# Audio tower on eight cores: another order of the front, another place for the compact M, and both values of a unit in one slot

## What was changed

The calls of the front stand in another order on all engines: the turns of x and of z, the deviations, the splits, the Gram matrices and their masked copies come sooner relative to the feature products, the mixing factors later; two fills stand ahead of `turn_z(1)`. The compact M goes to a PSUM bank of its own and is formed between the first and the second G product instead of behind the first mixed tile. Piece 1 of M, which equals piece 0, is copied by ScalarE instead of being cut again by VectorE. Two fills fewer stand ahead of the wide M, two more ahead of G1, and those behind G3 are laid out anew. In the slots, the values of both elements of a unit are formed in slot 2 and in slot 10, where before element 0 came two slots sooner. What is computed stays the same.

```diff
@@ front_tensor: TensorE
                 conv(0)
                 turn_x(1)
                 keep_busy(3, 3)
+                turn_x(2)
                 conv(1)
-                turn_x(2)
                 turn_x(3)
-                keep_busy(2, 3)
                 conv(2)
                 turn_z(0)
                 conv(3)
+                keep_busy(2, 0)
                 turn_z(1)
                 project(0)
                 project(1)
                 grams(0)
                 project_q(0, T_Q1)
                 turn_z(2)
+                grams(1)
                 project_q(1, T_Q2)
-                grams(1)
-                project_q(0, T_Q3)
                 turn_z(3)
                 project(2)
-                project_q(2, T_K1)
+                project_q(0, T_Q3)
                 project(3)
                 grams(2)
+                project_q(2, T_K1)
+                grams(3)
                 project_q(0, T_K2)
-                grams(3)
-                project_q(3, T_K3)
+                project_q(0, T_K3)
                 gather()
@@ front_scalar: ScalarE (qk_weights is cut in two: high_wqk and high_bias)
-                qk_weights()
+                high_wqk()
+                keep_x(2)
                 deviation(0)
-                keep_x(2)
+                high_bias()
                 keep_x(3)
                 deviation(1)
+                split_z(0)
                 high_weights(Q_COLS)
-                split_z(0)
+                split_z(1)
                 high_weights(KV_COLS)
-                mixing_roots()
-                split_z(1)
                 deviation(2)
                 keep_qk(0)
+                keep_qk(1)
+                mixing_roots()
                 deviation(3)
-                keep_qk(1)
-                keep_q1()
                 split_z(2)
                 split_z(3)
+                keep_q1()
                 keep_qk(2)
+                keep_qk(3)
                 keep_k1()
-                keep_qk(3)
@@ front_gpsimd: GpSimd
                 center(1)
-                scale_factors()
                 norm(1)
...
                 center(3)
+                norm(3)
+                scale_factors()
                 twin_factor()
-                norm(3)
                 mixing_products()
@@ front_vector: VectorE
                 features(0)
+                signs(2)
                 moment_sums(0)
-                signs(2)
+                signs(3)
                 mean_variance(0)
-                signs(3)
+                features(1)
                 inverse(0)
-                features(1)
-                low_bias()
                 moment_sums(1)
                 mean_variance(1)
                 features(2)
+                inverse(1)
+                low_bias()
+                split_z(0)
                 moment_sums(2)
-                inverse(1)
+                mean_variance(2)
+                split_z(1)
                 features(3)
-                split_z(0)
-                mean_variance(2)
                 moment_sums(3)
-                split_z(1)
+                inverse(2)
                 mean_variance(3)
-                inverse(2)
+                own_blocks(0)
+                inverse(3)
                 inverses()
-                inverse(3)
-                own_blocks(0)
-                product(T_Q2)
                 split_z(2)
                 own_blocks(1)
+                split_z(3)
+                product(T_Q2)
                 product(T_Q3)
-                split_z(3)
+                own_blocks(2)
                 shift()
-                own_blocks(2)
+                own_blocks(3)
                 product(T_K2)
-                own_blocks(3)
                 product(T_K3)
@@ PSUM banks (GATHER_BANK 4 becomes 6)
-        FIRST_BANKS = {T_Q1: 4, T_Q2: 0, T_Q3: 5, T_K1: 1, T_K2: 6, T_K3: 2, T_V: 3, T_G1: 3, T_G2: 0, T_G3: 1}
-        FIRST_PARTS = {2: SIDE, 3: O_BANK, 4: T_BANK}
+        FIRST_BANKS = {T_Q1: 4, T_Q2: 0, T_Q3: 5, T_K1: 1, T_K2: 4, T_K3: 5, T_V: 3, T_G1: 3, T_G2: 0, T_G3: 1}
+        FIRST_PARTS = {2: SIDE, 3: T_BANK, 4: M_BANK}
+        COMPACT_BANK = O_BANK
+        PIECES_OF = {T_G1: 2, T_G2: 6, T_G3: 10}
@@ slot: TensorE
-                        if s in (0, 2) and not first:
-                            values(2 * p - 1, S - 3, 1, s // 2, 1 - par)
-                        if s in (8, 10):
-                            values(2 * p, S - 3, 0, (s - 8) // 2, par)
+                        if s == 2 and not first:
+                            for b in range(2):
+                                values(2 * p - 1, S - 3, 1, b, 1 - par)
+                        if s == 10:
+                            for b in range(2):
+                                values(2 * p, S - 3, 0, b, par)
@@ prologue: TensorE (G products wait for PIECES_OF[k] pieces and for two twins)
                         pe.wait_ge(b_step, SIGNED)
-                        keep_busy(6, FILL_BANK)
+                        keep_busy(4, FILL_BANK)
                         pe.wait_ge(rest_free, RESTS_TAKEN[R_WALL + 2])
-                        m_products(2 * H, ident[0:BH, 0:2 * H], wide_ready)
-                        for k in (T_G1, T_G2, T_G3):
-                            if k == T_G3:
-                                pe.wait_ge(rest_free, RESTS_TAKEN[R_Y])
-                            product(k)
-                        keep_busy(4, M_BANK)
-                        pe.wait_ge(mixed_ready, 1)
-                        m_products(B, bmask[0:BH, 0:B], m_ready)
-                        pe.wait_ge(mixed_ready, 2)
+                        m_products(M_BANK, 2 * H, ident[0:BH, 0:2 * H], wide_ready)
                         keep_busy(2, FILL_BANK)
+                        product(T_G1)
+                        pe.wait_ge(rest_free, RESTS_TAKEN[-1])
+                        m_products(COMPACT_BANK, B, bmask[0:BH, 0:B], m_ready)
+                        product(T_G2)
+                        product(T_G3)
+                        pe.wait_ge(side_free, PROLOGUE.index(T_G2) + 1)
+                        keep_busy(5, FILL_BANK)
+                        for n in range(FT):
+                            pe.wait_ge(mixed_ready, n + 1)
+                            keep_busy(2, FILL_BANK)
                         difference(0)
@@ prologue: ScalarE
                             scaled(0, n, 0)
-                        act.wait_ge(rest_free, RESTS_TAKEN[-1])
-                        scaled(0, 3, 0)
+                        for n, (m, rows) in enumerate(((mbh, 128), (mbl, C))):
+                            act.wait_ge(piece_ready, n + 1)
+                            nc.scalar.copy(m[0:rows, :, 1], m[0:rows, :, 0].bitcast(F32)).then_inc(twin_ready, 1)
                         feature(PROLOGUE.index(T_G1), T_G1, 0, 0)
                         act.wait_ge(side_free, PROLOGUE.index(T_G1) + 1)
+                        scaled(0, 3, 0)
+                        act.wait_ge(m_ready, 1)
+                        nc.scalar.copy(mch[:] ..., ps[:, COMPACT_BANK, 0:12 * B] ...).then_inc(mch_ready, 1)
+                        act.wait_ge(piece_ready, PIECES_OF[T_G3])
                         scaled(0, 4, 0)
                         for n in range(TILES):
                             high(n)
-                            if n == 2:
-                                act.wait_ge(m_ready, 1)
-                                nc.scalar.copy(mch[:] ..., ps[:, M_BANK, 0:12 * B] ...).then_inc(mch_ready, 1)
...
@@ grassmann and prologue: VectorE
-                        for n in range(6):
+                        for k, n in enumerate((0, 2, 3, 4, 5)):
...
                         for n in range(FT + 1):
                             mixed(0, n, 0)
-
+                        low_compact()
                         mixed(0, FT + 1, 0)
                         low(0, 2, 0)
-                        low_compact()
```

More of the change, by code:

```diff
@@ L150, in audio_tower @@
             sem("inverse_ready"), sem("mixing_step"), sem("shift_ready"), sem("mix_ready"))
-        GATHER_BANK, TOPS_BANK, M_BANK, O_BANK = 4, 7, 2, 6
+        GATHER_BANK, TOPS_BANK, M_BANK, O_BANK = 6, 7, 2, 6
         packed["wall"] = oT[:].rearrange("p a b n -> p (a b n)")[:, PW:PW + 2 * (E + E * C)]
@@ L395, in keep_x, with high_wqk, high_bias @@
                                          ACT.Copy, scale=4.0).then_inc(xs_ready, 1)
-                def qk_weights():
+                def high_wqk():
                     act.wait_ge(loaded["weights"], 16)
                     nc.scalar.copy(wqkh[:], cst["wqk"]).then_inc(act_hi, 1)
+                def high_bias():
                     nc.scalar.copy(qkb[:], cst["qk_bias"][0:Y_LOW + 1]).then_inc(act_hi, 1)
@@ L814, in audio_tower @@
                 sem("mcl_ready"))
-            difference_ready = sem("difference_ready")
+            difference_ready, twin_ready = sem("difference_ready"), sem("twin_ready")
             qs_high, piece_ready = sem("qs_high"), sem("piece_ready")
@@ L992, in feature @@
```

(34 more changed lines are left out.)

## The program it belongs to

```python
def _L0_attn_ref(x, w_qkv, b_qkv, w_proj, ...):
    qkv = (x @ w_qkv.T + b_qkv).reshape(b, n, 3, h, hd).transpose(2, 0, 3, 1, 4)
    q, k, v = (qkv[0], qkv[1], qkv[2])
    qgr, _ = jnp.linalg.qr(q)
    kgr, _ = jnp.linalg.qr(k)
    attn_grass = jnp.einsum('bhnd,bhmd->bhnm', qgr, kgr) ** 2 * grassman_scale
    dots = jnp.einsum('bhnd,bhmd->bhnm', q, k)
    a = jnp.concatenate([dots * scale, dots ** 2 * riem_scale, attn_grass], axis=1)
    a = (a - bn_mean[:, None, None]) * inv + bn_beta[:, None, None]
    a = jnp.einsum('oc,bcnm->bonm', conv_w, a) + conv_b[None, :, None, None]
    a = jax.nn.softmax(a, axis=-1)
    out = jnp.einsum('bhnm,bhmd->bhnd', a, v)
    return out.transpose(0, 2, 1, 3).reshape(b, n, c) @ w_proj.T + b_proj
...
h = _L0_tok_ref(x, ...)                    # sign(x) conv sign(kernel), batch norm: (64, 248, 64)
h = h + _L0_attn_ref(_layernorm(h), ...)
h = h + _L0_ffn_ref(_layernorm(h), ...)    # gelu layer, softmax gate, the best expert of 8
```

## The kernel as it stood

| | |
|---|---|
| time, median of 2 runs | 314.35 us (314.32 to 314.38) |
| the profiled execution: its time; span of its slowest core | 314.31 us; 312.5 us |
| spans of the 8 cores | 308.8 to 312.5 us |
| busy: TensorE, VectorE, ScalarE, GpSimd | 292.0, 259.8, 218.6, 185.9 us |
| the chain that ended last, by engine | TensorE 60%, VectorE 18%, issue 8%, GpSimd 7%, ScalarE 3%, DMA 3% |

### Its profile

One profiled execution on the slowest core, in us unless ns is written; L12 is line 12 of the kernel. 1 busy time (PEld: TensorE's weight loads), 2 busy tenths in 40 slices (PEclk: granted clock), 3 DMA queues, 4 the chain that ended last, 5 costly groups with the idle time before them and its releaser, 6 DMA issues.

```text
span 312.5 us, 6873 instructions; the slowest of 8 cores (308.8 to 312.5 us)
## 1 busy us (share of the span) xinstructions
PE 292.0 (93%) x2538; PEld 257.5 (82%) x2538; DVE 259.8 (83%) x597; ACT 218.6 (70%) x445; POOL 185.9 (59%) x231
## 2 busy tenths in 40 slices
PE   7889998997999999999999989999999999899990
PEld 2678666686989978998997889899899999699990
DVE  2646884899999999899999999999999773578885
ACT  2556655768687888787778778687787768937440
POOL 7391000677566787855677766567575454257895
PEclk9979588999999999999999999999999999999996
DMA  7733000000000000000000000000000000000002
GB/s 165 250 68 67 2 0 2 0 3 0 2 0 2 2 1 3 0 2 0 2 0 3 0 3 2 1 2 1 2 0 2 3 0 0 2 3 0 2 8 57
DMA packets 6517, 5.19 MB, mean 17 GB/s; under 512 B 4589, under 2 KB 5973, under 8 KB 6485
## 3 DMA queue, kind: packets, MB, share of 16 engines
q1 hardware_dynamic: 5753, 4.19, 5.3%
q10 hardware_dynamic: 732, 0.58, 0.8%
HBM read 3.24 MB, written 0.51 MB: 12 GB/s over the span
## 4 chain that ended last, share of the span: by engine, by line
PE 60%; DVE 18%; issue 8%; POOL 7%; ACT 3%; DMA 3%; ACTq 0%; DVEq 0%; POOLq 0%
PE ps L1059 24%; PE ps L982 6%; PE ps L1074 6%; DVE fx L1775 5%; POOL Fl L1578 5%; PE ps L1089 4%; DVE Fh L1784 4%; PE ps L1154 3%; DMA kconv<-in_kconv 3%; DVE nmax L1874 2%; PE ps L1012 2%; PE ps L1006 1%; PE ps L979 1%; ACT prob L1360 1%; PE ps L1007 1%
## 5 line engine op out<-in xcount | busy, mean ns | idle before, releaser
L1578 POOL TENSOR_TENSOR Fl<-fx,Fh 128x496 fp32r<-128x496 f32 x79 | 100.8, 1281 | 73.6 <-DVE Fh L1784 63.4
L1059 PE MATMUL ps<-fkh,Fh 128*124 128x248 f32 x384 | 71.0, 293 | 0.4 <-DVE Fh L1784 0.4
L1775 DVE SCALAR_TENSOR_TENSOR fx<-fg,mix,ps 128x496 f32<-128x496 f32 x96 | 68.8, 720 | 0.9 <-ACT ps L1296 0.6
L1059 PE MATMUL ps<-fkh,Fl 128*124 128x248 f32 x384 | 65.6, 279 | 2.7 <-POOL Fl L1578 2.5
L1296 ACT ACTIVATE ps<-fq,mix 128x496 f32<-128x496 f32 x96 | 65.3, 683 | 1.2 <-DVE fx L1775 1.1
L1059 PE MATMUL ps<-fkl,Fh 128*124 128x248 f32 x384 | 64.8, 277 | 0.0
L1360 ACT ACTIVATE prob<-ps,nmax 124x248 f32<-124x248 f32 x128 | 52.7, 465 | 12.1 <-DVE nmax L1874 11.9
L1059 PEld LDWEIGHTS ps<-fkh,Fl 128*124 128x124 f32 x384 | 53.0, 185 | 4.3 <-POOL Fl L1578 3.7
L1369 ACT COPY probT<-ps 124x496 f32<-124x496 f32 x62 | 35.6, 574 | 29.5 <-PE ps L1074 29.0
L1059 PEld LDWEIGHTS ps<-fkh,Fh 128*124 128x124 f32 x384 | 53.7, 186 | 2.8 <-DVE Fh L1784 1.2
L1784 DVE CAST Fh<-fx 128x496 fp32r<-128x496 f32 x90 | 55.2, 613 | 0.0
(11 more groups left out here) (269 smaller groups left out, 511.6 us busy)
## 6 DMA issues: line engine op xcount, KB each, us to landing
xt<-in_x SPq DMA_DIRECT2D x3, 224.0 KB, 7.0
late<-in_late SPq DMA_DIRECT2D x1, 644.0 KB, 10.4
oT<-in_wall SPq DMA_DIRECT2D x1, 520.0 KB, 11.0
zs<-zh SPq DMA_DIRECT2D x8, 62.0 KB, 2.1
zs<-zl SPq DMA_DIRECT2D x8, 62.0 KB, 2.1
out_dram<-h_all SPq DMA_DIRECT2D x4, 112.0 KB
wf<-in_wf SPq DMA_DIRECT2D x1, 416.0 KB, 9.3
weights<-in_weights SPq DMA_DIRECT2D x1, 256.0 KB, 8.2
```

Source lines behind the costliest of these rows:

```text
L1059: mm = pe.matmul(dst, F_[:, u % 2, o, ft, b * N + t * NT:b * N + (t + 1) * NT], k_[:, par, ft, b * N:(b + 1) * N], start=n == 0, stop=n == ...
L1578: gp.tensor_tensor(Fl[:, u % 2, o, ft, :], fx[:, k % 4], Fh[:, u % 2, o, ft, :].bitcast(F32), ALU.subtract).then_inc(lo_ready[True], 1)
L1775: nv.scalar_tensor_tensor(out=fx[:, k % 4], in0=fg[:, (par + shift) % 2, ft, :], scalar=mix[:, 1, ft, head:head + 1], in1=part(n), op0=ALU ...
```

## A guess before measuring

TensorE was taken as busy nearly throughout the slots, so the gain lay in the serial stretch before them: -2.8 - 0.5 + 0.5 - 0.5 - 0.3 = -3.6 us, giving 310.8 us, 8 in 10 between 308.3 and 313.3.

## Measured

Change in run time: -1.1%.

The kernel after takes 311.68 us by the median of its runs, the kernel before 315.06 us in the same comparison. The ratio is 0.9889, with a 95% interval of 0.9853 to 0.9925, so the gain is 3.5 us (2.4 to 4.6). The profiled execution took 312.53 us; the spans of its cores are 305.8 to 310.7 us.

What follows compares the result with a forecast made beforehand.

Steps and rivals of the forecast that it cites:

- the front: Ahead of the gather: reordered calls let the gather begin 2.5 to 3 us sooner; entered in the sum as -2.8 us.
- the pairing of the values: In the slots: pairing the values groups removes a few switches between shapes, about 0.3 us in all.
- the second turn of z: In the front: it stood idle 1.19 us and was placed about 1 us earlier.
- the projections at full clock: In the front, after the second turn of z: 3.7 us of projections lose about 1.5 us at full clock.
- the later turns: In the front: they and Gram matrices stop queueing behind feature products, moving by as much or a little more.
- Fewer fills ahead of the wide M: Ahead of the wide M, where TensorE is late: two fewer of ten fills give 0.5 us.
- the compact M ahead of G2 and G3: Now on the path, 1.57 us; with one cut piece fewer on VectorE (0.5 us gain), together +0.5 us.
- fills and an earlier low compact: Before the slots: fills that hold the clock up and an earlier low compact give back about 0.5 us.
- The rival: Slots: paired values starve VectorE, up to 1 us in seven slots; compact M and clock add; about 316 us, no separate chance.

## Review

### Why the total was right and several of its terms were not

The forecast of 310.8 us, a gain of 3.6 us, meets the measured 311.68 us and 3.5 us. But its sum put 2.8 us on the front and 0.3 us on the pairing of the values, where the traces show 0.9 us and 1.8 us; misses of opposite sign cancelled, so that the total met is luck.

**The main cause, the largest single part, is the pairing of the values in the slots.** The forecast said that pairing removes a few switches between shapes, about 0.3 us in all. With the pairing alone put into the old kernel the time fell by 2.0 us (0.4% to 0.9%), and the way from the first to the last score product fell from 204.6 to 202.8 us, on every core. With all of the change but the pairing that way was 204.3 us. The mechanism was named, the size was wrong by a factor of six: a lone values group costs TensorE 1.09 us, two side by side 1.92 us, so each of the 7 joints, the places on a core where two groups now touch, saves 0.26 us. The forecast had the 1.02 us of a group in its rows, but did not compare the distance between the score products around it with that of a slot without values; no row it showed gives its 0.3 us. That it is the touching of the two groups and not the slot in which they stand was shown by putting both in one slot with a turn between them: the way stayed at 204.6 us. The values products write strips of 9 partitions out of 32, the score products and turns 124 partitions. The Trainium skill says, in TensorEngine Tiling (Array Packing), Tiling Modes, that changing the tiling mode, not just the tile, drains TensorE. No run here shows the mode or a drain as such; what the traces show is that one way in and out of the values less saves 0.26 us.

**The front gave 0.9 us, not 2.5 to 3.** The forecast had the second turn of z 1 us sooner, the projections at full clock, and the later turns moving by as much or more. The first came near, with 0.8 us by the median of the cores (16.24 to 15.46 us). The second was read from the slowest core alone: before, four of eight cores ran these projections at full clock already (a granted clock of 1.00 from 17 to 20 us) and four at 0.50 to 0.61, and after, seven ran at 1.00, so only half of the cores had that to win. The third failed: the third turn of z moved by 0.9 us only, because it stands behind the first Q product, which waits for the transfers that stack z. Before, that wait was 0.6 to 1.2 us on the four cores with fast projections and nothing on the four with slow ones, which hid it; after, it was 0.7 to 1.4 us on seven cores. With that product moved behind the turn the turn came 1.45 us and the gather 0.92 us sooner, about half of what was missing. Besides, two feature products now stand between the last Gram products and the gather, where before there was one: from the start of the last Gram products to the gather it is 1.73 us, before 1.27. What kept the rest of the forecast gain away stays open.

**Fewer fills ahead of the wide M: the size fits.** The forecast gave 0.5 us for two fills. On the slowest core the row of ten fills took 2.41 us before, that of eight 1.96 us after. Core for core the way from the gather to the wide M falls into groups, at 16.5, 17.9 to 18.1 and 19.3 us before and at 16.0, 17.4 to 17.7 and 18.8 us after (one core at 15.3); the long ways go with a low granted clock, 0.81 from 36 us to the wide M on a core with 19.3 us before, 1.00 on one with 16.5. The median from the gather to the first piece of M, 19.60 us before and 19.06 us after, does not show the 0.5 us by itself: with the pairing alone, which leaves that stretch as it was, it was 18.2 us.

**The compact M cost more than was put down for it, and the tail behind it gave more back.** The forecast had +0.5 us for the compact M ahead of G2 and G3, less the piece that VectorE no longer cuts, and -0.5 us for fills and an earlier low compact. From the first piece to the first mixed tile the median rose by 2.0 us (5.09 to 7.08), and from there to the first score it fell by 1.6 us (5.28 to 3.72); in sum +0.4 us. With the compact M put back behind the first mixed tile the first way was 4.20 us and the whole, to the first score, 8.55 us instead of 10.80, and the time 5.3 us (3.8 to 6.9) under that of the old kernel. So this one part of the change worked against the rest. Part of it is clock: the forecast counted its 1.57 us at full clock, and on five of eight cores the compact M and the two G products behind it ran at the half or near it, 4.0 to 4.3 us together against 2.4 us on the other three. Nor was the compact M free in its old place, beside VectorE's mixing, as the forecast had it: in the three kernels with the old order ten of 24 cores ran it in 2.73 us instead of 1.57, and there the way from the first mixed tile to the first score was 6.56 us, on the others 3.9 to 5.1.

**The rival did not come true.** The slower end was to come from 2 us of values in one slot that starve VectorE. The way through the slots became 2.05 us shorter on the median core, and no core's was longer than before.

The medians add up to -0.9 in the front, -0.5 at the fills, +0.4 between pieces and first score, and -2.05 in the slots, 3.05 us; the rest to 3.5 us is within the interval. The two terms between the gather and the first score are less sure than the others, as kernels with the same code there differ by 1 us and more in these medians. Of the 2.05 us some 0.3 us is not the pairing; it arises ahead of the second slot, and its cause was not shown. The times alone do not rank the parts: the pairing alone gave 2.0 us and all of the change but the pairing 2.3 us (1.5 to 3.1). The slowest of eight cores sets the time, and the first score of a core varies by nearly 5 us, so the profiled executions themselves differ by 1.8 us only.

### What to carry to other kernels

Read the price of a group of products from the distance between its neighbours, with and without it, and not from its duration: where TensorE changes between kinds of product, two groups side by side can cost less than two alone (here 1.92 us instead of 2.18). When many cores run the same program, read an idle time or a half clock on all cores before it is put into a sum; the slowest core of one execution may show an accident. An engine that runs in order takes a wait for a transfer along for all that stands behind it, so an instruction whose input comes by DMA is put behind those whose inputs are there; here that brought the gather 0.92 us sooner.

### What was not expected of the hardware

On core 3 of the kernel after TensorE counts as busy for all of 48 to 51 us, with the compact M in it, and the granted clock is the half (1.2 GHz); it stays there through G2 and G3 and rises in the stretch with the fills (stretches; length, busy time and count of PE, PEld, DVE, ACT, POOL, clock, DMA):

```profile
48.00:51.00 3.00, 3.00 (x50) 2.88 (x50) 0.91 (x4) 1.88 (x4) 0.00 (x0) 0.50 0.00 0
51.00:54.00 3.00, 3.00 (x11) 2.63 (x12) 1.78 (x3) 0.70 (x2) 0.00 (x0) 0.50 0.00 0
54.00:57.00 3.00, 3.00 (x12) 2.04 (x11) 3.00 (x6) 2.56 (x5) 1.98 (x2) 0.90 0.00 0
```

Core 0 of the same execution ran the same instructions at full clock. So the same instructions take 2.4 us on some cores and 3.9 to 4.3 us on others. In the three kernels that have this stretch unchanged the fast cores were 0, 2 and 4, then 5, 6 and 7, then 4, 5 and 7. In the three kernels with the compact M behind the first mixed tile and the old fills, two, four and four of eight cores ran it in 2.73 us; with it put back there in the kernel after, all eight ran it in 1.57 us. What decides it was not shown.
